# Attention of a 16-head block: the position tables shifted on the way out, and the scores of two heads issued together

**Profile.** The page is one execution under the profiler, slowest core; times in us unless marked ns, Lnnn a source line. Parts: engine busy times, 40 slices in busy tenths (PEclk is TensorE's granted clock), DMA queues, the critical chain, the costliest instruction groups (busy, mean ns, idle before and its releaser), DMA issues. The chain is left out here.

```text
span 4588.5 us, 84666 instructions
## 1 busy us (share of the span) xinstructions
PE 3600.3 (78%) x22270; PEld 2673.5 (58%) x22270; DVE 2685.5 (59%) x6305; ACT 2472.4 (54%) x4412; POOL 2274.3 (50%) x1778
## 2 busy tenths in 40 slices
PE   6683999999999999999999557566629999899700
PEld 4562666666666666666666456555527878788600
DVE  3662555555555555555555366565528888788687
ACT  0341777777777777676777322221127777777500
POOL 0003343443343333444433167777737777677666
PEclk7896999999999999999999776666669999999855
DMA  3698999999999999999999534444488888788799
GB/s 144 200 314 262 292 304 308 305 301 306 310 299 308 299 297 300 302 299 300 303 303 294 167 141 171 160 170 166 185 305 274 276 279 274 262 273 280 244 414 407
DMA packets 556297, 1238.72 MB, mean 270 GB/s; under 512 B 72812, under 2 KB 158605, under 8 KB 546398
## 3 DMA queue, kind: packets, MB, share of 16 engines
q1 hardware_dynamic: 500782, 1070.21, 75.8%
q0 software_dynamic: 55296, 167.85, 9.2%
q10 hardware_dynamic: 176, 0.20, 0.0%
HBM read 667.74 MB, written 570.24 MB: 270 GB/s over the span
## 5 line engine op out<-in xcount | busy, mean ns | idle before, releaser
L882 DVE CUSTOM_DVE_ANT_0 at_scores<-at_bS,at_CS 128x512 f32<-128x512 f32 x1034 | 727.3, 703 | 986.9 <-PE at_bS L938 976.8
L839 ACT ACTIVATE at_probs<-at_scores,at_negmax 128x512 f32<-128x512 f32 x1034 | 747.3, 723 | 597.7 <-DVE at_negmax L882 579.8
L1782 POOL DMA_INDIRECT yk<-sx_y,sx_ids x640 | 671.5, 1049 | 307.9 <-issue 214.9
L812 POOL TENSOR_TENSOR at_tri_val<-at_tri,at_genC 128x768 f32<-128x768 f32 x131 | 193.3, 1476 | 1264.0 <-DVE at_genC L872 1263.9
L947 PE MATMUL at_bT<-at_ident,at_probs 128*128 128x128 f32 x4128 | 630.8, 276 | 0.0
L1249 POOL DMA_INDIRECT rows<-po_hrow,po_idx x512 | 533.0, 1041 | 154.5 <-issue 149.9
L847 ACT ACTIVATE at_probsT<-at_bT 128x512 f32<-128x512 f32 x1032 | 602.3, 584 | 0.0
L938 PE MATMUL at_bS<-at_ident,at_PS 128*128 128x128 f32 x2585 | 592.5, 328 | 0.0
L947 PEld LDWEIGHTS at_bT<-at_ident,at_probs 128*128 128x128 f32 x4128 | 504.9, 146 | 1.0 <-issue 0.6
L938 PEld LDWEIGHTS at_bS<-at_ident,at_PS 128*128 128x128 f32 x2585 | 390.2, 207 | 184.3 <-issue 116.1
L872 DVE COPY at_genC<-at_bC 128x512 f32<-128x512 f32 x528 | 362.5, 687 | 83.0 <-PE at_bC L919 81.2
(11 more groups left out here) (281 smaller groups left out, 7255.7 us busy)
## 6 DMA issues: line engine op xcount, KB each, us to landing
scrC<-at_genC SPq DMA_DIRECT2D x130, 1024.0 KB, 7.9
scrP<-at_genP SPq DMA_DIRECT2D x130, 1024.0 KB, 10.0
sx_xr<-rows SPq DMA_DIRECT2D x164, 640.0 KB, 4.6
at_CS<-scrC SPq DMA_DIRECT2D x260, 320.0 KB, 5.7
at_PS<-scrP SPq DMA_DIRECT2D x260, 320.0 KB, 6.3
fi_yk<-yk SPq DMA_DIRECT2D x18, 4096.0 KB, 19.7
sx_raw<-in_wexp SPq DMA_DIRECT2D x164, 385.0 KB
at_st<-stack SPq DMA_DIRECT2D x264, 208.0 KB
```

Source lines behind the costliest of these rows:

```text
L839: nc.scalar.activation(probs[t % 2][:, :], scores[t % 2][:, :], ACT.Exp, bias=negmax[:, qb:qb + 1], scale=-1.0).then_inc(exped, 1)
L882: nc.vector.tensor_tensor_reduce(out=scores[t % 2][:, :], in0=b_S[t % 2][:, :], in1=of_head(CS[n // 2 % NB][:, qb, :], n % 2), scale=-SCAL ...
L1782: nc.gpsimd.indirect_dma_start(d["yk"], bass.IndirectOffsetOnAxis(ap=ids[j][:, t:t + 1], axis=0), y[j][:, t, :], None).then_inc(added[j % ...
```

**Old kernel.**

| what | value |
| --- | --- |
| median of 3 executions | 4578.24 us (4576.18 to 4606.35) |
| the profiled execution: its time, its span | 4590.32 us, 4588.5 us |
| 330 to 2500 us (nearly all of it attention): PE, DVE, ACT, POOL busy | 1994.60, 1099.26, 1480.16, 857.26 us of 2170 |
| the same stretch: granted TensorE clock, DMA share, rate | 0.96, 1.02, 300 GB/s |
| 2500 to 3340, 3340 to 4340, 4340 to 4588 us: PE busy | 516.61, 860.41, 0.00 us |
| 0 to 330 us: PE busy | 228.70 us |
| C and P table write, 1024 KB each: issue to landing (median, whole run) | 7.9, 10.0 us |
| C and P table read, 320 KB piece: issue to landing (median, whole run) | 5.7, 6.3 us |

**Computes.**

```python
scores = einsum('bhqd,bhkd->bhqk', Q, K) * scale               # 16 heads of 16
c2p = einsum('bhqd,shd->bhqs', Q, pos_key) * scale             # 256 positions s
c2p = take_along_axis(c2p, clip(k - q + 128, 0, 255), -1)      # for query q, key k
p2c = einsum('bhkd,shd->bhks', K, pos_query) * scale
p2c = swapaxes(take_along_axis(p2c, clip(q - k + 128, 0, 255), -1), -1, -2)
probs = softmax(scores + c2p + p2c)
ctx = einsum('bhqk,bhkd->bhqd', probs, V)
```

**Patch.** The row pitch of a table in DRAM is 384 positions (3,072 bytes, as two heads lie side by side). Before, rows were written at that pitch and read at 383. Now they are written at 385, table P one position further along, and read at 384. The tile order in a pair changes from all of the even head, then all of the odd one, to query block by query block with the two heads next to each other. TensorE issues the query-key matmuls of both heads one after another (even head, odd head), then the table transposes of each, once in two steps, and waits ahead of it for both banks to be free; the value matmuls move to just behind it.

```diff
@@ def alloc / helpers
-        negmax = sb("at_negmax", [P, TT])
+        negmax = sb("at_negmax", [P, PAIR])
+        def tile(t):
+            return 2 * (t // PAIR) + t % 2, t % PAIR // 2
@@ write
-                    sp.dma_start(d[t][i, 2 * P:2 * P + size].rearrange("(t p n) -> p t n", p=P, n=2 * PITCH)
-                                 [:, :, 0:2 * S], src[i][:, :, :]).then_inc(written[k][i], 16)
+                    a = d[t][i, 2 * (P + k):2 * (P + k) + size]
+                    sp.dma_start(bass.AP(a.tensor, a.offset, [[2 * (PITCH + 1), P], [2 * P * PITCH, TT], [1, 2 * S]]),
+                                 src[i][:, :, :]).then_inc(written[k][i], 16)
@@ shear
-                    a = d[t][i, 2 * (P - k):2 * (P - k) + size]
+                    a = d[t][i, 2 * P:2 * P + size]
...
-                                     bass.AP(a.tensor, a.offset + 2 * (P * PITCH + r * PITCH),
-                                             [[2 * (PITCH - 1), 64], [2 * P * PITCH, 2], [1, 2 * HALF]]))\
+                                     bass.AP(a.tensor, a.offset + 2 * (P * PITCH + r * (PITCH + 1)),
+                                             [[2 * PITCH, 64], [2 * P * PITCH, 2], [1, 2 * HALF]]))\
...
-                                     bass.AP(a.tensor, a.offset + 2 * (blk * P * PITCH + r * (PITCH - 1) + skip + c0),
-                                             [[2 * (PITCH - 1), 64], [1, 2 * n]])).then_inc(sheared[k][i], 16)
+                                     bass.AP(a.tensor, a.offset + 2 * ((blk * P + r) * PITCH + skip + c0),
+                                             [[2 * PITCH, 64], [1, 2 * n]])).then_inc(sheared[k][i], 16)
@@ exp, copy, bias (ScalarE, VectorE)
-                n, qb = t // TT, t % TT
+                n, qb = tile(t)
...
-                                     bias=negmax[:, qb:qb + 1], scale=-1.0).then_inc(exped, 1)
+                                     bias=negmax[:, t % PAIR:t % PAIR + 1], scale=-1.0).then_inc(exped, 1)
@@ score (TensorE)
-            def score(it, t):
-                n, qb = t // TT, t % TT
-                u, left = rows_of(n)
-                u, right = rows_of(n, 3 * DK)
+            def score(it, t0):
+                n, qb = tile(t0)
                 q = slice(qb * P, (qb + 1) * P)
                 if qb == 0:
                     pe.wait_ge(sheared[1][n // 2 % NB], dma_at(PIECES * (use(it, n // 2) + 1)))
-                pe.wait_ge(biased, at(it * TILES + t - 1))
+                pe.wait_ge(biased, at(it * TILES + t0))
                 if qb:
-                    nc.tensor.matmul(b_S[t % 2][:, 0:qb * P], st[u][left, 0, q], st[u][left, 1, 0:qb * P],
-                                     start=True, stop=True, skip_group_check=True)
-                nc.tensor.matmul(b_S[t % 2][:, qb * P:T], st[u][right, 0, q], st[u][right, 1, qb * P:T],
-                                 start=qb == 0, stop=True, skip_group_check=True)
-                for kb in range(max(qb - 1, 0), min(qb + 2, TT)):
-                    mm = nc.tensor.matmul(b_S[t % 2][:, kb * P:(kb + 1) * P], of_head(PS[n // 2 % NB][:, kb, :], n % 2)[:, q],
-                                          ident[:, :], start=False, stop=True, is_transpose=True,
-                                          skip_group_check=True)
-                mm.then_inc(scored, 1)
+                    for h in range(2):
+                        u, left = rows_of(n + h)
+                        nc.tensor.matmul(b_S[h][:, 0:qb * P], st[u][left, 0, q], st[u][left, 1, 0:qb * P],
+                                         start=True, stop=True, skip_group_check=True)
+                for h in range(2):
+                    u, right = rows_of(n + h, 3 * DK)
+                    nc.tensor.matmul(b_S[h][:, qb * P:T], st[u][right, 0, q], st[u][right, 1, qb * P:T],
+                                     start=qb == 0, stop=True, skip_group_check=True)
+                for h in range(2):
+                    for kb in range(max(qb - 1, 0), min(qb + 2, TT)):
+                        mm = nc.tensor.matmul(b_S[h][:, kb * P:(kb + 1) * P],
+                                              of_head(PS[n // 2 % NB][:, kb, :], h)[:, q],
+                                              ident[:, :], start=False, stop=True, is_transpose=True,
+                                              skip_group_check=True)
+                    mm.then_inc(scored, 1)
@@ the TensorE loop
                 for k, t, tr, new in steps():
-                    score(it, t)
-                    turn(it, tr)
-                    if new:
-                        generate(it, *new)
                     if k % 2 == 0:
+                        score(it, t)
...
                         mm.then_inc(summed, 1)
+                    turn(it, tr)
+                    if new:
+                        generate(it, *new)
```

More of the change, by code:

```diff
@@ L839, in exp @@
                 nc.scalar.activation(probs[t % 2][:, :], scores[t % 2][:, :], ACT.Exp,
-                                     bias=negmax[:, qb:qb + 1], scale=-1.0).then_inc(exped, 1)
+                                     bias=negmax[:, t % PAIR:t % PAIR + 1], scale=-1.0).then_inc(exped, 1)
             def copy(it, tr):
-                n, qb = tr // TT, tr % TT
+                n, qb = tile(tr)
                 act.wait_ge(turned, at(it * TILES + tr + 1))
@@ L874, in bias @@
             def bias(it, t):
-                n, qb = t // TT, t % TT
+                n, qb = tile(t)
                 dve.wait_ge(scored, at(it * TILES + t + 1))
                 dve.wait_ge(exped, at(it * TILES + t - 1))
-                if qb == 0:
+                if t % PAIR == 0:
                     dve.wait_ge(sheared[0][n // 2 % NB], dma_at(PIECES * (use(it, n // 2) + 1)))
@@ L884, in bias @@
                     scale=-SCALE, scalar=BIG, op0=ALU.add, op1=ALU.min,
-                    accum_out=negmax[:, qb:qb + 1]).then_inc(biased, 1)
+                    accum_out=negmax[:, t % PAIR:t % PAIR + 1]).then_inc(biased, 1)
             for u in range(2):
@@ L956, in _ @@
             for t in range(LEAD):
-                score(0, t)
+                if t % 2 == 0:
+                    score(0, t)
                 if next_block(t):
```

**After the run.** The kernel now needs 2.0% more time.

The median is 4685.64 us (4650.73 to 4690.22, 5 runs) against 4578.24 us before; the ratio, taken over all runs of both kernels, is 1.0203, with a 95% interval of 1.0174 to 1.0232. The change made the kernel 2% slower: the medians lie 107 us apart, and the ratio stands for 93 us. The profiled execution of after was the shortest one (a span of 4648.8 us against 4588.5), so its trace shows only 60 us of that.

A forecast was written before the change was run, and what follows sets the result against it. Two close limits were taken to bound attention: TensorE at 16.2 us a pair and SyncE's transfer loop at 15.7. From 4578 us, 50 went for the loop's limit and 50 for faster reads: about 4478 us, range 4340 to 4610.

The forecast's parts named there:

- SyncE's loop of reads, write and landing is as long as TensorE's work: In attention, SyncE's turn per pair takes 15.7 us without TensorE in it, close to TensorE's 16.2 us a pair.
- unchanged transfers leave 50 us to gain: In attention, with transfers as before, the loop holds a pair at 15.7 to 15.8 us: 128 x 0.4 = 50 us less.
- the aligned reads, with the shifted writes taken off, bring 0.4 us a pair and 50 us in all: In SyncE's loop, table reads from even addresses at 3,072-byte pitch, writes not: a gain of 0.4 us a pair, another 50 us.
- The prediction's way to the slower side: In SyncE's loop, 3,080-byte-pitch writes land 1.5 us later, reads gain nothing: 17.2 us, 4706 us; over 1% slower at 0.16.
- two heads' matmuls on different halves of the rows overlap: On TensorE, query-key matmuls of both heads overlap as value matmuls do, so four times of 0.4 us per pair go.
- this is worth 1.3 us a pair to TensorE: On TensorE in attention, 1.6 us saved less 0.3 taken back, from 16.2 to 14.9 us a pair.
- the 14.9 that was forecast: In attention, the time TensorE alone would need per pair, in us; 165 us less in all.
- the 1.6 that was forecast: On TensorE, the saving per pair from overlapping query-key matmuls, 4 x 0.4 us.
- against 0.3: On TensorE, 0.3 us a pair taken back: both banks free before a double score, and VectorE's table copy between two biases.

**Why the prediction was wrong.**

**The main cause.** The kernel became 2.0% slower because the table rows, which had all begun at multiples of 512 bytes in DRAM, are now written with a shift, each row 8 bytes further along than the last. Each 1 MB table write lands 0.7 to 0.8 us later (7.9 to 8.6 us, 10.0 to 10.8), and SyncE's loop, in which a pair's reads wait for that landing, grew by 0.70 us a pair (from the C write to the reads 8.44 to 9.14 us), an estimated 90 us over 128 pairs, where the ratio stands for 93. With little but the writes under way the DMA engines moved 375 GB/s where they had moved 406, and they were full both times. With the new table transfers alone the kernel took 4673.9 us (before: 4591.1 in the same runs), with the new order alone 4572.9. In a kernel that leaves the diagonal shift out, moving every written row by 8 bytes, at an unchanged pitch, raised the time from 4569.1 to 4673.5 us (ratios to the kernel before 0.9952 and 1.0205) and brought the same fall in rate, from 406 to 376 GB/s. What inside the transfer costs the time is not shown.

**That SyncE's loop of reads, write and landing is as long as TensorE's work: right,** and it decided the case. Its length of 15.7 us was read from one ordinary turn. In every fourth pair a context store and a load of values (784 KB together) go out as well, and the turn behind them took 18.30 us against 15.71 for the others, so the mean was 16.35 us. The prediction also said that TensorE has no part in the loop, but SyncE waited for it ahead of the head loads in nearly every turn (467 us between 500 and 2400 us).

**That unchanged transfers leave 50 us to gain: too much.** With the old transfers and the new order a pair took 16.29 us instead of 16.35, and the kernel 18 us less (ratio 0.9956). The prediction took an ordinary turn for all of them, but those gained nothing (15.71 before, 15.77 with the new order), and the long ones only came down from 18.30 to 17.87. The transfers bound the kernel before too, by more than the 23.9 us of TensorE's wait suggested. SyncE's wait for TensorE ahead of the head loads (467 us) ran while the write was landing, and when it shrank to 98 us, the wait behind it, for the write, grew from 172 to 451 us.

**That the aligned reads, with the shifted writes taken off, bring 0.4 us a pair and 50 us in all: this is the step that failed.** The two together cost 0.70 us a pair. The reads did land faster, by 0.3 to 0.5 us, but the loop's part from the first read to the next write stayed at 7.92 us, nearly all of it the time in which SyncE issues twelve reads at 0.63 us each. With the writes aligned, the kernel took 4569.1 us with aligned reads and 4572.9 us with the old ones. The write's landing is waited for in full, on the other hand, so its 0.7 us counted whole. The prediction put no cost of their own on the writes. It looked at how much of the loop the reads fill, and not at what ends each part of it: an issue ends the one, a landing the other. Nor did it reckon with the load of the DMA engines, whose share was 1.04 between 1000 and 2000 us before and after: with engines that are hardly ever idle, a slower write has no slack to hide in. Whether reads that took less of the engines' time would have brought the landing forward stays open, as the rate hardly changed when only the reads were aligned (304 to 305 GB/s).

The prediction's way to the slower side had this mechanism: the writes land 1.5 us later, the reads gain nothing, 4706 us. That this comes so near the measured 4686 us is luck, as two sizes were off in opposite ways: the landing grew by 0.7 us and not 1.5, and the loop it was added to was 16.35 us long and not 15.7. With 0.7 us the same sum gives 15.7 + 0.7 = 16.4 us a pair, 0.2 more than TensorE's 16.2, and some 4604 us. A slowdown of over 1% was priced at a chance of 0.16, and the range ended at 4610.

The Trainium skill ("DMA: Bandwidth & Descriptors", section "How a descriptor splits into AXI transactions") says, of what a descriptor reads, that one which does not start on a multiple of 256 bytes begins with a transaction from the boundary below, and pays for the bytes that it does not use. Here it is the written side that was moved. If the same held there, a 2,048-byte table row would take nine transactions in place of eight, an estimate by that page; no run here counts transactions. The trace agrees in direction (8.6 against 7.9 us for the C write, 375 against 406 GB/s). For reads the rule applies as the page states it: those before, at 3,064 bytes pitch, landed sooner once aligned (5.7 to 5.4 us, with the writes aligned in both).

**That two heads' matmuls on different halves of the rows overlap: right. That this is worth 1.3 us a pair to TensorE: about twice too much.** Two such matmuls took 0.33 us together, one had taken 0.32. With eight of the twelve reads of a pair left out, where no transfer holds TensorE, the new order took 14.92 us a pair, the 14.9 that was forecast. But the old order took 15.62 there, not 16.2 (4385.3 against 4480.8 us in all), so the order is worth 0.70 us and not 1.3. The prediction's 14.9 was right by luck: it took 1.3 us off a pair of 16.2 us, 0.6 us of which had been the transfers' and was put down to TensorE. In those two kernels TensorE's busy time fell by 1.24 us a pair (15.16 to 13.92), against the 1.6 that was forecast, and its idle time rose by 0.54 (0.46 to 1.00), against 0.3; the runs don't share the idle time out among its waits.

The Trainium skill ("TensorE: Matmul & The Clock Gate", section "Why this matters for your kernels") says that matmuls of few rows, each in row groups of its own, run at the same time. The trace agrees: two of 64 rows took 0.33 us and one 0.32, two of 48 rows took 0.39 us, as one did.

**What to carry to other kernels.**

Where a buffer is written to DRAM and read back shifted, the shift has to lie on one side, and here the side was worth 2%: ask for each side whether the loop waits for its landing or only for its issue, and put the shifted addresses where only the issue counts. Look at the load of the DMA engines as well: where they are hardly ever idle, whatever makes one transfer slower lengthens the turn. When two loops are of nearly equal length, the small wait of one for the other does not tell how much room is left; a wait that stands in front of a transfer's landing covers it, so take the whole turn apart, from issue to issue, over all turns, before pricing a saving on either side. A test that shortens one loop on purpose shows what the other is really worth.

**What the runs showed of the hardware that was not expected.**

- Eight bytes matter in rows of 2,048. With the written rows moved by that much and nothing else changed, a 1,024 KB write landed in 8.5 us in place of 7.8 while other transfers ran, and the DMA engines moved 291 in place of 305 GB/s between 1000 and 2000 us, at a share of 1.04 both times. In 3 us with little but such writes under way it was 376 in place of 406 GB/s.
- 784 KB of other transfers, issued behind one turn's writes, made the next turn 2.6 us longer (18.30 against 15.71 us). At the 302 GB/s of the stretch from 1000 to 2000 us they would take an estimated 2.7 us.
- Reads of 2,560-byte rows gained less from a start on a multiple of 512 bytes (5.7 to 5.4 us, with the writes aligned in both), without any effect on the time of the kernel.
- SyncE's issue of a table read of 64 partitions took some 0.63 us (four in 2.52), with the DMA engines at a share of 1.04, and hardly less (two in 1.23 to 1.25) at 0.90. Eight reads fewer brought the part from reads to write from 7.92 to 4.13 us in the new order, 2.5 us of it the issue of four reads and most of the rest waits for GpSimd's table.
